# Attention scores from 32-row array tiles, with compact even/odd-head key copies and four PSUM banks for the scores

**Profiler page.** One profiled execution on the slowest core, in us unless ns is written; L12 is line 12 of the kernel. 1 busy time (PEld: TensorE's weight loads), 2 busy tenths in 40 slices (PEclk: granted clock), 3 DMA queues, 4 the chain that ended last, 5 costly groups with the idle time before them and its releaser, 6 DMA issues.

```text
span 420.2 us, 7686 instructions
## 1 busy us (share of the span) xinstructions
PE 343.3 (82%) x2097; PEld 227.3 (54%) x2098; DVE 238.3 (57%) x638; ACT 183.7 (44%) x481; POOL 110.3 (26%) x109
## 2 busy tenths in 40 slices
PE   3778888885877677765516999999999999999982
PEld 3346666664344333434413667767767767766762
DVE  3689888877679999998481333333333233233220
ACT  1437555554799989942500422332232232242240
POOL 5311920013222222021012042243233233234122
PEclk9899999998699999996555999999999999999998
DMA  7994768640000000020061022112012112112100
GB/s 237 262 331 152 262 214 304 204 141 2 0 2 1 2 0 0 2 101 2 0 204 39 15 30 43 25 27 37 16 25 37 28 25 37 32 18 36 25 5 0
DMA packets 23196, 30.71 MB, mean 73 GB/s; under 512 B 2788, under 2 KB 20264, under 8 KB 23048
## 3 DMA queue, kind: packets, MB, share of 16 engines
q10 hardware_dynamic: 10544, 16.78, 11.8%
q0 software_dynamic: 4416, 5.22, 7.7%
q1 hardware_dynamic: 8216, 8.47, 7.1%
HBM read 26.22 MB, written 5.14 MB: 75 GB/s over the span
## 4 chain that ended last, share of the span: by engine, by line
PE 59%; DVE 14%; issue 8%; ACT 8%; DMA 4%; SPq 3%; ACTq 1%; DVEq 1%; POOLq 0%
PE bank_s L772 19%; PE bank_o L792 19%; PE bank_p L468 6%; PE bank_s L512 4%; ACT k_bd L1376 3%; DMA w_sb<-in_L_attn_wo 3%; PE bank_tr L468 2%; PE bank_qk L489 2%; DVE rmax L869 2%; PE bank_p L550 2%; PE bank_s L509 2%; PE bank_qk L723 1%; DVE pT L880 1%; SPq L291 1%; SPq L294 1%
## 5 line engine op out<-in xcount | busy, mean ns | idle before, releaser
L1567 ACT ACTIVATE pT<-bank_p,bias_col 128x128 f32<-128x128 f32 x184 | 50.2, 383 | 127.0 <-PE bank_p L468 127.0
L772 PE MATMUL bank_s<-w_sb,wproj 128*128 x184 | 85.3, 607 | 1.0 <-DVE wproj L1305 0.7
L792 PE MATMUL bank_o<-w_sb,pT 128*128 x368 | 83.3, 379 | 1.1 <-ACT pT L1567 1.1
L792 PEld LDWEIGHTS bank_o<-w_sb,pT 128*128 128x128 f32 x368 | 68.2, 190 | 10.1 <-issue 1.8
L457 POOL DMA_INDIRECT out<-wproj,target_i x23 | 36.5, 1585 | 121.8 <-DVE meta L1312 100.0
L1300 DVE COPY probs<-bank_s 128x512 f32<-128x512 f32 x46 | 31.8, 692 | 56.2 <-PE bank_s L772 56.2
L772 PEld LDWEIGHTS bank_s<-w_sb,wproj 128*128 128x128 f32 x184 | 34.1, 196 | 36.0 <-issue 36.0
L1319 DVE TENSOR_TENSOR wproj<-bank_o,k_bd 128x256 f32<-128x256 f32 x23 | 9.8, 425 | 67.1 <-PE bank_o L792 67.1
L468 PE MATMUL bank_p<-ident,probs 128*128 128x128 f32 x312 | 42.9, 275 | 1.9 <-DVE x_sb L1149 0.7
L468 PEld LDWEIGHTS bank_p<-ident,probs 128*128 128x128 f32 x312 | 35.4, 141 | 7.8 <-ACT probs L1366 3.1
L512 PE MATMUL bank_s<-k_bd,qT 128*64 128x512 f32 x128 | 36.8, 654 | 0.0
(11 more groups left out here) (205 smaller groups left out, 473.9 us busy)
## 6 DMA issues: line engine op xcount, KB each, us to landing
w_sb<-in_L_ffn_w ACTq DMA_DIRECT2D x15, 1024.0 KB, 7.7
rows<-xr SPq DMA_DIRECT2D x1, 1056.0 KB, 5.5
ctx_sb<-in_ctx SPq DMA_DIRECT2D x16, 64.0 KB, 4.0
w_sb<-in_L_ffn_w SPq DMA_DIRECT2D x1, 1024.0 KB, 5.5
k_bd<-in_L_ffn_b SPq DMA_DIRECT2D x1, 1024.0 KB, 4.8
out<-x_sb SPq DMA_DIRECT2D x1, 1024.0 KB, 7.6
x_sb<-in_x SPq DMA_DIRECT2D x1, 640.0 KB, 6.1
wproj<-rows,source_i POOLq DMA_INDIRECT x23, 2.9
```

The costliest lines, as they stand in the source:

```text
L772: last = pe.matmul(bank_s[half][:, :], xgT[:, k, :], w1_sb[:, at(e, 1), k, half * 512:(half + 1) * 512].rearrange("p e f -> p (e f)"), sta ...
L792: last = pe.matmul(bank_o[:, 0:D], gT[:, c, :], w2_sb[:, at(e, 1), c, :].rearrange("p e d -> p (e d)"), start=(c == 0), stop=(c == FC - 1))
L1567: last = act.activation(gT[:, 4 * g + c, :], bank_p[g][:, c * P:(c + 1) * P], ACT.Gelu, bias=b1_col[:, bass.ds(e * FC + (4 * g + c), 1)])
```

**Old kernel.**

| | before |
|---|---|
| time, median of 3 runs | 420.21 us (419.99 to 422.69) |
| span of the profiled execution | 420.2 us |
| TensorE matmul busy | 343.3 us (82%) |
| VectorE busy | 238.3 us (57%) |
| ScalarE busy | 183.7 us (44%) |
| GpSimd busy | 110.3 us (26%) |

**Task.**

```python
def cross(query, key, value, Wq, bq, Wk, bk, Wv, bv, Wo, bo):   # 16 heads of 16
    Q = (query @ Wq + bq).reshape(B, Tq, H, Hd).transpose(0, 2, 1, 3)
    K = (key @ Wk + bk).reshape(B, Tk, H, Hd).transpose(0, 2, 1, 3)
    V = (value @ Wv + bv).reshape(B, Tk, H, Hd).transpose(0, 2, 1, 3)
    scores = jnp.einsum('bhqd,bhkd->bhqk', Q, K) / scale
    causal = jnp.triu(jnp.ones((Tq, Tk), bool), k=1)
    attn = jax.nn.softmax(jnp.where(causal[None, None], -jnp.inf, scores), axis=-1)
    out = jnp.einsum('bhqk,bhkd->bhqd', attn, V)
    return out.transpose(0, 2, 1, 3).reshape(B, Tq, D) @ Wo + bo

def own(x, wq, wk, wv, wo, gq, gk, gv, go):                     # 16 heads of 16
    q, k, v = (bitlinear(x, w, g) ... )     # RMS norm, gain, int8 rounding, ternary weights
    att = jnp.einsum('bhqd,bhkd->bhqk', q, k) * (1.0 / np.sqrt(head_dim))
    att = jax.nn.softmax(jnp.where(causal, att, -jnp.inf), axis=-1)
    y = jnp.einsum('bhqk,bhkd->bhqd', att, v)
    return bitlinear(y, wo, go)

x = x + cross(layernorm(x), ctx, ctx, ...)
x = x + own(layernorm(x), ...)
x = x + experts(layernorm(x), ...)
```

**Modification.** The keys are now kept in kb, which holds for each group two copies of the transposed keys, one with the odd heads' rows zeroed and one with the even heads' rows zeroed. ScalarE alone makes them. A score matmul takes 32 rows (two heads) of queries and keys and gives 64 x 128 results; 16 of them make a tile's scores. The results go to four PSUM banks, one for each 32-row block, and the causal mask is added to each bank by a matmul of its own. Two of the four banks are those of the query/key and the value projections, so the scores of a tile also wait until the keys and values have been read out of them, and the projections of the next tile wait until the scores have been read. The order of heads in probs changes, and the indexing of pT with it. The second pair of key transposes of the own attention goes away, b2_row gets a buffer and an earlier load, and ctx_sb shares z's memory.

```diff
         r2 = sb("r2", [P, 2, T])
-        ctx_sb = sb("ctx_sb", [P, 2, D])
         xn = sb("xn", [P, D])
         xcT = sb("xcT", [P, 4 * P])
         qT = sb("qT", [P, KC, P])
         kT = sb("kT", [P, KC, P])
-        k_bd = sb("k_bd", [P, KC, 2, HG, S])
+        kb = sb("kb", [P, KC, 2, P])
+        bk_par = sb("bk_par", [P, KC, 2])
+        b2_row = sb("b2_row", [P, E, D])
         v_bd = sb("v_bd", [P, 2, 2, PAIRS, VW])
         rmax = sb("rmax", [P, H])
         probs = sb("probs", [P, H, S])
...
         z = sb("z", [P, 3, D])
+        ctx_sb = z[:, 0:2]
         zi = sb("zi", [P, 3, D], BF16)
...
-        bank_tr, bank_qk, bank_v = bank("bank_tr"), bank("bank_qk"), bank("bank_v")
-        bank_s = [bank("bank_s0"), bank("bank_s1")]
+        bank_tr = bank("bank_tr")
+        score_banks = stack.enter_context(nc.psum_tensor("score_banks", [P, 4, 512], F32))
+        bank_qk, bank_v = score_banks[:, 0], score_banks[:, 1]
+        bank_s = [score_banks[:, 2], score_banks[:, 3]]
         bank_p = [bank("bank_p0"), bank("bank_p1")]
         bank_o = bank("bank_o")
...
-            sp.wait_ge(own.scores_done, 2 * T)
-            sp.dma_start(b2_row, b2.partition_broadcast(P)).then_inc(b2_ready, 16)
+            sp.dma_start(b2_row[:], b2.partition_broadcast(P)).then_inc(b2_ready, 16)
...
             def cross_queries_keys(t):
                 pe.wait_ge(cross.tr_copied, t + 1)
                 after(pe, cross.q_ready, t)
-                after(pe, cross.k_ready, t)
+                after(pe, cross.kb_ready, t)
+                after(pe, cross.shifted[0], t)
                 for w in range(2):
...
             def cross_values(t):
                 after(pe, cross.vbd_ready, t)
+                after(pe, cross.shifted[0], t)
                 for k in range(KC):
                     last = pe.matmul(bank_v[:, 0:D], xcT[:, (2 + k) * P:(3 + k) * P], wproj[:, 2, k, :],
                                      start=(k == 0), stop=(k == KC - 1))
@@ -501,17 +503,22 @@
 
             def scores(a, t):
                 pe.wait_ge(a.q_ready, t + 1)
-                pe.wait_ge(a.kbd_low_ready, t + 1)
-                pe.wait_ge(a.kbd_high_ready, t + 1)
-                for g in range(KC):
-
-                    after(pe, a.shifted[g], t)
-                    pe.matmul(bank_s[g][:, :], ident_bf[:], causal[:].unsqueeze(1).to_broadcast([P, HG, S]),
+                pe.wait_ge(a.kb_ready, t + 1)
+                pe.wait_ge(a.vbd_ready, t + 1)
+                after(pe, a.shifted[0], t)
+                after(pe, a.shifted[1], t)
+                for i in range(4):
+                    pe.matmul(score_banks[:, i, 0:4 * S], ident_bf[:],
+                              causal[:].unsqueeze(1).to_broadcast([P, 4, S]),
                               start=True, stop=False, skip_group_check=True)
-                    for b in range(2):
-                        last = pe.matmul(bank_s[g][S * b:S * b + S, :], qT[:, g, S * b:S * b + S],
-                                         k_bd[:, g, b].rearrange("p h s -> p (h s)"),
-                                         start=False, stop=True, skip_group_check=True)
+                for half in range(2):
+                    for g in range(KC):
+                        for i in (2 * half, 2 * half + 1):
+                            rows_ = slice(32 * i, 32 * i + 32)
+                            for b in range(2):
+                                last = pe.matmul(score_banks[S * b:S * b + S, i, P * g:P * g + P],
+                                                 qT[rows_, g, S * b:S * b + S], kb[rows_, g, :, S * b:S * b + S],
+                                                 start=False, stop=True, skip_group_check=True)
                     last.then_inc(a.scores_done, 1)
 
             def probs_transposes(a, t, g):
...
                         last = pe.matmul(bank_o[S * b:S * b + S, c * VW:(c + 1) * VW],
-                                         pT[:, c, S * b:S * b + S], v_bd[:, par, b, c, :],
+                                         pT[:, 2 * (c % 4) + c // 4, S * b:S * b + S], v_bd[:, par, b, c, :],
                                          start=True, stop=True)
...
             def own_front(t):
                 pe.wait_ge(own.ints_ready, t + 1)
 
-                after(pe, own.kbd_low_ready, t)
-                after(pe, own.kbd_high_ready, t)
+                after(pe, own.kb_ready, t)
                 tr = bank_tr[:, :].bitcast(BF16)
                 for n in range(3):
...
@@ -565,6 +571,7 @@
                 pe.wait_ge(own.tr_copied, t + 1)
                 after(pe, own.q_ready, t)
                 after(pe, own.k_ready, t)
+                after(pe, own.shifted[0], t)
...
@@ -583,10 +590,6 @@
                 pe.wait_ge(own.k_ready, t + 1)
                 for k in range(KC):
                     last = transpose(bank_tr[:, k * P:(k + 1) * P],
-                                     kT[:, :, :].rearrange("p a b -> p (a b)")[:, k * P:(k + 1) * P], ident[:])
-
-                for k in range(KC):
-                    last = transpose(bank_v[:, D + k * P:D + (k + 1) * P],
                                      kT[:, :, :].rearrange("p a b -> p (a b)")[:, k * P:(k + 1) * P], ident[:])
                 last.then_inc(own.kt_done, 1)
 
...
@@ -831,20 +834,6 @@
                                   mv[:, 0, at(t, 1), 0], rstd[:, 0, at(t, 1)],
                                   ALU.subtract, ALU.mult).then_inc(cross.xn_ready, 1)
 
-            def key_blocks(a, t):
-
-
-                dve.wait_ge(a.k_ready, t + 1)
-                after(dve, a.scores_done, 2 * t)
-                for i in range(2):
-                    rows_ = slice(32 * i, 32 * i + 32)
-                    for g in range(KC):
-                        last = dve.tensor_tensor(
-                            k_bd[rows_, g, :, 2 * i:2 * i + 2, :],
-                            kT[rows_, g, :].rearrange("p (b s) -> p b s", b=2).unsqueeze(2).to_broadcast([32, 2, 2, S]),
-                            odd_head[rows_, :].unsqueeze(1).unsqueeze(3).to_broadcast([32, 2, 2, S]), ALU.mult)
-                last.then_inc(a.kbd_low_ready, 1)
-
             def value_blocks(a, t, par, put):
...
@@ -865,13 +854,14 @@
             def shift(a, t):
                 for g in range(2):
                     dve.wait_ge(a.scores_done, 2 * t + g + 1)
-                    s = bank_s[g][:, :].rearrange("p (h s) -> p h s", s=S)
-                    dve.tensor_reduce(rmax[:, HG * g:HG * g + HG], s, AX.X, ALU.max).then_inc(a.max_done, 1)
+                    s = score_banks[:, 2 * g:2 * g + 2, 0:4 * S].rearrange("p i (h s) -> p i h s", s=S)
+                    m = rmax[:, HG * g:HG * g + HG].rearrange("p (i h) -> p i h", i=2)
+                    dve.tensor_reduce(m, s, AX.X, ALU.max).then_inc(a.max_done, 1)
                     dve.wait_ge(a.max_done, 2 * t + g + 1)
 
                     after(dve, a.pt_done[g], t)
-                    dve.tensor_tensor(probs[:, HG * g:HG * g + HG, :], s,
-                                      rmax[:, HG * g:HG * g + HG].unsqueeze(2).to_broadcast([P, HG, S]),
+                    dve.tensor_tensor(probs[:, HG * g:HG * g + HG, :].rearrange("p (i h) s -> p i h s", i=2), s,
+                                      m.unsqueeze(3).to_broadcast([P, 2, 4, S]),
                                       ALU.subtract).then_inc(a.shifted[g], 1)
 
             def copy_probs(a, t):
...
 
             def first_stats(lo, hi, loaded):
                 dve.wait_ge(loaded, 16)
@@ -932,7 +926,6 @@
 
             first_stats(1, 3, second_ready)
             dve.wait_ge(const_ready, CONSTS)
-            key_blocks(cross, 0)
             dve.wait_ge(bv_ready, 16)
             value_blocks(cross, 0, 0, cross_values)
 
...
                 return buf[:, at(t, 1), :].rearrange("p a d -> p (a d)")
-
-            def own_key_blocks(t):
-
-                dve.wait_ge(own.kt_done, t + 1)
-                after(dve, own.scores_done, 2 * t)
-                for i in range(OWN_LOW):
-                    rows_ = slice(32 * i, 32 * i + 32)
-                    last = dve.tensor_tensor(
-                        k_bd[rows_, :, :, 2 * i:2 * i + 2, :].rearrange("p k b h s -> p (k b) h s"),
-                        bank_v[rows_, D:2 * D].rearrange("p (n s) -> p n s", s=S).unsqueeze(2)
-                        .to_broadcast([32, 2 * KC, 2, S]),
-                        odd_head[rows_, :].unsqueeze(1).unsqueeze(3).to_broadcast([32, 2 * KC, 2, S]), ALU.mult)
-                last.then_inc(own.kbd_low_ready, 1)
 
             def own_norm(t):
 
...
                     ternary_scales()
                 if more:
-                    key_blocks(cross, t + 1)
                     value_blocks(cross, t + 1, 1 - par, cross_values)
                 if sums == 0:
                     ternary_sums(0)
...
                 if back >= 1:
                     own_out_gain(t - 1)
-                if more:
-                    own_key_blocks(t + 1)
                 copy_probs(own, t)
```

(53 more changed lines are left out.)

**After the run.** The kernel now needs 4.3% more time.

The changed kernel takes 440.54 us (median of 4 runs, 440.13 to 444.6) against 421.45 us for the kernel before on the same chip: a ratio of 1.043, 95% interval 1.037 to 1.049. It is slower, by about 19 us. Some executions of one and the same kernel fall into a slower state, and ratios and intervals here leave these out. The profiled execution has a span of 438.1 us (before: 420.2).

The account below looks back on a forecast made before the run. TensorE (82% busy) was taken to do most of a 10.5 us cross step. The sum was 420.2 - 5 (cross attention) + 12 + 1 (own wait) + 2 (clock) = 430 us, range 421 to 440.

Parts of the forecast that it names:

- a 5 us gain in the cross attention: Cross attention: 0.8 us gained a step over some six steps, 5 us in all.
- 13 us lost to a new wait in the own attention: Own attention: scores also wait for v_bd, made last by ScalarE; 2 us in each of six steps, 1 us in the first.
- 2 us for a lower clock: Own attention: TensorE idle about 4 us in each step, so 2 us added as an estimate for a partial loss of clock.
- The wait for the key blocks: Cross step: TensorE waits 0.86 us at its end for key blocks; the change drops ScalarE's 1.81 us on k_bd.
- the copy of the probabilities: Cross step: four half-wide key activations replace two plain copies ahead of the probability copy, about 0.6 us.
- packing: Cross step: score products of a half took 1.01 us; packed on 32-row tiles the whole block loses 0.2 to 1.2 us.
- The other side: Row tiles run four at a time, a cross step loses 1.3 us, own stage hides half the wait: 415 us; faster 0.08.

**Why the prediction was right in its way and wrong in its size.**

The forecast was 430 us (421 to 440) against 420.2 us: slower, by a 5 us gain in the cross attention, 13 us lost to a new wait in the own attention, and 2 us for a lower clock. The measured 440.5 us is just outside, and the loss of 19 us is about twice the 10 us forecast. The cause is the new wait in the own attention, and the larger part of what it cost is the halved clock of TensorE that came with it: holding the clock up took 16.8 us out of the own attention, where I had put 2.

**The wait was foreseen.** Two of the four score banks are those of the key/query and the value projections, so the scores of a tile cannot start until v_bd of that tile has been made. In the own attention ScalarE makes v_bd last, behind a rounding that waits for VectorE's reciprocal at the end of its own step. The own attention went from 94.7 to 121.3 us. The wait closes a loop: reciprocal, rounding 1.57 us, v_bd 1.48 us, masks and scores, rmax, and so on to the next reciprocal. With v_bd moved ahead of the rounding, and nothing else changed, the changed kernel takes 416.25 us instead of 440.5; with that one wait put into the kernel before, it takes 461.7 us instead of 422.8. With the wait out of the way the change is a gain: the kernel is 1.4% faster than before, by its cross attention; its own attention takes 94.4 us, as before.

**Cross attention: right in kind, too small.** I had 0.8 us a step; it was 1.6 (10.53 to 8.95), and 8.1 us in all up to the own attention. In the three later runs of the changed kernel with other own steps, where the cross attention is the same, it was 5.1 to 6.4 us in all, since a load at the start landed later; the whole of it near my 5 us is luck. The wait for the key blocks (0.86 us) went as forecast, and the copy of the probabilities came 0.8 us later where I had 0.6 (the four key activations are 128 x 128 each, as wide as the two that they replace, not half as wide). The mis-sized term is the scores: I allowed 0.2 to 1.2 us for packing, and masks with scores went from 2.72 to 1.19 us, 1.5 us less. The score matmuls alone went from two times 1.01 us to 0.65 us, 3.1 times faster. The Trainium skill, "TensorE: Matmul & The Clock Gate", Part 3, gives 3.07 times for four row tiles of 512 columns; this trace comes close to it, though its tiles have 128 columns and are packed by columns too. The "TensorEngine Tiling (Array Packing)" page of the Trainium skill, Gotcha 1, says that different row tiles must write different PSUM banks; this kernel gives each of its four row tiles a bank, and the sharing of two of them brings the wait. No run here tried fewer banks.

**The wait itself: about right.** I had 2 us a step at full clock. With TensorE's idle places filled by matmuls that nothing reads, so that the clock was full, a step of the last five took 11.7 us (58.7 over five) against 10.1 before at full clock (50.3 over five): 1.7 us. Over the whole own attention it was 9.8 us (104.5 us, 92.75 to 197.26, against 94.7) where I had 13; the kernel before had lost time to a half clock of its own in the first of these tiles, which makes this difference smaller. The filling itself is in these numbers.

**The clock: the step that failed.** I saw that TensorE would stand idle and put 2 us on it, an estimate for a partial loss. The granted clock of the own stretch fell from 0.93 to a mean of 0.61, so it was at the lower of its two levels (1.2 GHz against 2.4) for most of the time. In four of the steps it was back at full and fell again in an idle time of TensorE of 3.2 to 4.2 us ahead of the scores; in the others it stayed down or fell behind shorter ones. The masks then took 1.01 us for 0.60, the value products in some steps 1.93 us for 1.13. Filling the idle places brought the own attention from 121.3 to 104.5 us, 16.8 us, and the kernel from 440.5 to 428.0 us (from 1.043 to 1.009 of the kernel before). So the halved clock was the larger part of the cost, some eight times my estimate. The wait was its main trigger but not the only one: with v_bd made early the clock rose from 0.61 to 0.77 only, and yet the loss of time was gone. The Trainium skill, "TensorE: Matmul & The Clock Gate", Part 1, says that the clock is gated by how busy TensorE has lately been; the trace agrees, since the clock rose from 0.61 to 0.99 when matmuls that nothing reads were added. The same Part of the Trainium skill page tells of a kernel whose clock fell again in every turn of its loop, behind a wait; here it fell so in most steps (0.50 to 0.74 from step to step), and the 16.8 us are 3.8% of 440.5.

**The other side.** I had named 415 us, if a cross step lost 1.3 us and the own stage hid half the wait. The cross step lost 1.6 us, but the own stage hid nothing. That the kernel with the wait out of the loop takes 416 us is another mechanism, and that the numbers meet is luck.

**What to carry to other kernels.**

When two uses come to share a PSUM bank, look up who empties the first one, and where in that engine's program it stands: behind a wait for a third engine, a harmless-looking share closes a loop across a whole step. Then look whether the reading can be moved ahead of that wait; here one move was worth 24 us. When a new wait leaves TensorE idle in each step (here for 3.2 to 4.2 us), price all of its matmuls on the chain at the lower clock, not a part of them, and look for the shorter idle times too. A low clock can hide in a kernel that has lost nothing: with v_bd early the own attention took as long as before, but a step at full clock took 9.39 us there and the steps at 0.65 to 0.72 took 10.95 to 11.6.

**What was not expected of the hardware.**

Filling the gap ahead of the scores alone, with 16 matmuls, brought the granted clock of six own steps from 0.61 to 0.79 only; with 20 there and with the two gaps of about 1 us filled as well it was 0.99. So the short gaps may have mattered too; which of the additions did it was not tried apart. With v_bd early, and no long gap ahead of the scores, the clock fell behind idle times of 2.2, 2.0 and 1.8 us. In the kernel before it fell once, behind 2.15 us of idle TensorE as the own attention began, and the first full step took 13.6 us against 9.7 to 10.4 for the later ones; the clock came back at 113.1 us and stayed for all the steps after. And the 16 score matmuls on 32 rows with 128 columns took 0.65 us together, 41 ns of it for each (0.65 over 16), where a 128-row matmul of 128 columns took 0.225 us (eight projection matmuls in 1.80 us).
